# A two-layer graph network: SyncE fetches three of every 224 gathered tiles row by row, ScalarE copies them in

**Trace summary.** How to read it: one execution, slowest core, us unless ns; L and a number is a source line. 1 busy time by engine, 2 the same in 40 slices (tenths; PEclk the granted TensorE clock), 3 DMA queues, 4 the chain that set the end, 5 groups by cost and what they waited for, 6 DMA issues and landing times. The chain is left out here.

```text
span 8303.2 us, 117907 instructions
## 1 busy us (share of the span) xinstructions
PE 6418.7 (77%) x32330; PEld 5412.8 (65%) x32330; DVE 3578.6 (43%) x10511; ACT 2563.4 (31%) x6546; POOL 6131.7 (74%) x6474
## 2 busy tenths in 40 slices
PE   4667777777777777888878878887888888888877
PEld 2667676776677767777766656665666666666655
DVE  7776555534555434333333333333333333333333
ACT  2554444434444434444421111111111111111111
POOL 3777777777777777777757777777777777777776
PEclk6555555555555555555578888888888888888888
DMA  4333333333333333333322232222222322322232
GB/s 115 71 71 69 63 63 63 63 63 62 63 63 63 63 63 73 81 78 81 83 74 77 82 84 81 82 82 84 82 82 83 84 80 83 84 81 80 84 84 75
DMA packets 481465, 631.67 MB, mean 76 GB/s; under 512 B 247111, under 2 KB 323534, under 8 KB 480348
## 3 DMA queue, kind: packets, MB, share of 16 engines
q0 software_dynamic: 206336, 427.94, 21.1%
q1 hardware_dynamic: 223408, 170.62, 8.9%
q10 hardware_dynamic: 51116, 25.89, 1.1%
HBM read 598.06 MB, written 25.90 MB: 75 GB/s over the span
## 5 line engine op out<-in xcount | busy, mean ns | idle before, releaser
L477 POOL DMA_INDIRECT at_rows_all<-hv,dst_i x3224 | 3051.7, 947 | 1106.8 <-issue 965.8
L1482 POOL DMA_INDIRECT co_h_src<-h,co_src_i x3224 | 3054.4, 947 | 1037.1 <-issue 1001.1
L837 PE MATMUL at_ps_agg<-at_shares_uw,at_rows_all 128*128 128x80 f32 x6448 | 1548.8, 419 | 993.1 <-DVE at_shares_uw L607 991.6
L837 PEld LDWEIGHTS at_ps_agg<-at_shares_uw,at_rows_all 128*128 128x128 f32 x6448 | 1397.4, 319 | 1133.6 <-DVE at_shares_uw L607 1115.9
L1547 DVE TENSOR_TENSOR co_msg<-co_ps_f,co_h_src 128x512 f32<-128x512 f32 x806 | 557.5, 692 | 2594.3 <-issue 1214.2
L1692 ACT ACTIVATE co_hid<-co_ps_hid,co_b_sb 128x512 f32<-128x512 f32 x806 | 553.9, 687 | 3365.6 <-PE co_ps_hid L1625 3365.4
L1648 PE MATMUL co_ps_agg<-co_share,co_msg 128*128 128x64 f32 x6448 | 957.0, 297 | 737.9 <-DVE co_msg L1547 737.0
L840 PE MATMUL at_ps_agg<-at_shares_uw,at_ones 128*128 128x80 f32 x6448 | 1492.2, 410 | 0.0
L950 ACT ACTIVATE at_ps_z<-at_shares_uw,at_rows_all 128x80 f32<-128x80 f32 x3224 | 871.1, 316 | 1975.8 <-DMA at_rows_all<-hv,dst_i 1752.8
L1633 PEld LDWEIGHTS co_ps_f<-co_w_sb,co_hid 128*128 128x128 f32 x6448 | 1163.1, 225 | 412.8 <-issue 355.3
L840 PEld LDWEIGHTS at_ps_agg<-at_shares_uw,at_ones 128*128 128x128 f32 x6448 | 1421.1, 323 | 0.0
(11 more groups left out here) (168 smaller groups left out, 3138.1 us busy)
## 6 DMA issues: line engine op xcount, KB each, us to landing
co_at<-in_attr SPq DMA_DIRECT2D x403, 256.0 KB
at_rows_all<-hv,dst_i POOLq DMA_INDIRECT x3224
co_h_src<-h,co_src_i POOLq DMA_INDIRECT x3224
at_shares_uw<-u_d SPq DMA_DIRECT2D x934, 40.0 KB, 2.9
hv<-at_rows_all ACTq DMA_DIRECT2D x14, 458.5 KB, 5.8
at_rows_all<-in_xT SPq DMA_DIRECT2D x14, 448.0 KB, 4.5
at_keys<-in_x SPq DMA_DIRECT2D x14, 448.0 KB
x<-at_sign_row ACTq DMA_DIRECT2D x14, 448.0 KB, 3.2
```

What stands on the lines that cost most here:

```text
L477: pool.indirect_dma_start(rows[j][:, t, :], None, hv[:, :], bass.IndirectOffsetOnAxis(e["dst_i"][:, n * UNIT + t:n * UNIT + t + 1], 0)).th ...
L837: nc.tensor.matmul(sums_of(n)[:, 0, t // each], rows[j][:, t, 0:D], share[q][:, t, :], start=t % each == 0, stop=t % each == each - 1)
L1482: pool.indirect_dma_start(h_src[q][:, t, :], None, h1[:, :], bass.IndirectOffsetOnAxis(src_i[q][:, t:t + 1], 0)).then_inc(gathered[2 * q + ...
```

**Starting point.**

| what | value |
|---|---|
| median of 3 runs | 8305.96 us |
| profiled execution, its time | 8304.86 us |
| profiled execution, its span | 8303.2 us |
| PE busy | 6418.7 us (77%) |
| PE weight loads | 5412.8 us (65%) |
| DVE (VectorE) busy | 3578.6 us (43%) |
| ACT (ScalarE) busy | 2563.4 us (31%) |
| POOL (GpSimd) busy | 6131.7 us (74%) |

**Computes.**

```python
C = 0.5 * (jnp.cos(edge_weight * (jnp.pi / CUTOFF)) + 1.0)
Wf = jnp.tanh(edge_attr @ W_f1 + b_f1) @ W_f2 + b_f2
Wf = Wf * C[:, None]
h = x @ W_in
msg = h[src] * Wf                       # the gather of h by edge
agg = jax.ops.segment_sum(msg, dst, num_segments=n_nodes)
out = jnp.tanh(agg @ W_out + b_out)
return out @ W_lin + b_lin              # then layernorm(x + this)
```

**Change tried.** In turns 4, 9 and 13 of each of the 12 groups GpSimd leaves out the last tile of the second step. SyncE loads the tile's 128 indices into one partition, reads them four at a time into registers and issues one DMA of one row (512 bytes) for each. ScalarE waits for the 128 rows, copies them into `h_src[1]` and counts `rows_taken`, which VectorE waits for and which frees the buffer for the next group. The loads of the attributes go from SyncE to ScalarE, behind the tanh of every second unit. GpSimd's turns run in the same loops as the other engines'.

```diff
...
 LINE_RISE, LINE_LAG = 55.8, 150.0
 LINE1_RISE, LINE1_LAG = 31.0, 132.0
 FINISH_AT, FINISH_TURNS = 22, 14
+BY_SP_AT = (4, 9, 13)
+BY_SP = len(BY_SP_AT)
 NODE_PARTS = [(NB * u, NB, 0) for u in range(NODE_STEPS - 1)] + [(NODE_BLOCKS - NB, 3, 0), (NODE_BLOCKS - 4, 4, 3)]
 LAST_PART = len(NODE_PARTS) - 1
 NUMBERED = 21
...
         attr_in, gathered = [sem(f"attr_in{q}") for q in range(2)], [sem(f"gathered{j}") for j in range(4)]
         ids_ready, hid_done, hid_ready, filtered, share_ready, msg_ready, summed, added = (
             sem(n) for n in ("ids_ready", "hid_done", "hid_ready", "filtered", "share_ready", "msg_ready", "summed", "added"))
+        row_ids, rows_by_sp = [[one(f"{n}{m}", s, d) for m in range(BY_SP)]
+                               for n, s, d in (("row_ids", [1, P], I32), ("rows_by_sp", [P, D], FP32))]
+        row_ids_in, rows_taken, rows_in = sem("row_ids_in"), sem("rows_taken"), [sem(f"rows_in{m}") for m in range(BY_SP)]
         out_weights_in, x1_in, pe_finished, dve_finished, act_finished, stored, shifted = (
             sem(n) for n in ("out_weights_in", "x1_in", "pe_finished", "dve_finished", "act_finished", "stored", "shifted"))
         block = ctx.enter_context(nc.Block())
...
             with engine.Fori(0, GROUPS) as g:
                 step = finish(g, g * (2 * FINISH_TURNS) + 2 * FINISH_AT)
                 for i in range(FINISH_TURNS):
-                    turn(g * FINISH_TURNS + (FINISH_AT + i), False, False)
+                    by_sp = (g, BY_SP_AT.index(i)) if i in BY_SP_AT else None
+                    turn(g * FINISH_TURNS + (FINISH_AT + i), False, False, by_sp,
+                         g * (16 * (UNIT * FINISH_TURNS - BY_SP)) + 16 * (UNIT * (FINISH_AT + i + 1) - sum(at <= i for at in BY_SP_AT)))
                     next(step, None)
                 for _ in step:
                     pass
             step = finish(GROUPS, 2 * AFTER)
             for it in range(AFTER, TURNS):
-                turn(it, False, it == TURNS - 1)
+                turn(it, False, it == TURNS - 1, None, 16 * (UNIT * (it + 1) - GROUPS * BY_SP))
                 if it == SHORT_AT:
                     for _ in step:
                         pass
...
             for tile, array in ((wo[:], w_out), (wl[:], w_lin), (bo[:], b_out), (bl_row[:], b_lin), (bl[:], b_lin.to_broadcast([P, D]))):
                 sp.dma_start(tile, array).then_inc(out_weights_in, 16)
 
-            def turn(it, first, end):
-                for q in range(1 if end else 2):
-                    sp.wait_ge(hid_done, it * 4 + 2 * q - 2)
-                    load(it, q)
-
-            def finish(g, steps):
+            def load_x1(g):
                 sp.wait_ge(dve_finished, g * 5 + 1)
                 sp.dma_start(xs[:, cols_of(g)], rows_of(x1, g)).then_inc(x1_in, 16)
                 if isinstance(g, int) and g == LAST_PART - 1:
                     sp.dma_start(xs[:, cols_of(LAST_PART)], rows_of(x1, LAST_PART)).then_inc(x1_in, 16)
-                yield
-
-            turns(sp, turn, finish)
+
+            def gather_rows(g, m):
+
+                sp.wait_ge(rows_taken, g * BY_SP + m + 1)
+                tile = (g * FINISH_TURNS + (FINISH_AT + BY_SP_AT[m])) * (2 * TS) + (2 * TS - 1)
+                sp.dma_start(row_ids[m][:], src_flat[bass.ds(tile * P, P)].unsqueeze(0)).then_inc(row_ids_in, 16)
+                sp.wait_ge(row_ids_in, g * (16 * BY_SP) + 16 * m + 16)
+                sp.sem_inc(c["gates_passed"], 1)
+                for r in range(0, P, 4):
+                    four = [sp.alloc_register(name=f"row{m}_{r + k}") for k in range(4)]
+                    sp.load(four, row_ids[m][0:1, r:r + 4])
+                    for k in range(4):
+                        node = sp.snap(four[k], min_val=0, max_val=NODES_P - 1)
+                        sp.dma_start(rows_by_sp[m][r + k:r + k + 1, :], h1[bass.ds(node, 1), :]).then_inc(rows_in[m], 16)
+                    for k in range(4):
+                        sp.free_register(four[k])
+
+            with sp.Fori(0, GROUPS) as g:
+                load_x1(g)
+                for m in range(BY_SP):
+                    gather_rows(g, m)
+            for g in range(GROUPS, LAST_PART):
+                load_x1(g)
 
         @block.gpsimd
         def _(pool):
-            def turn(it, first, end):
+            def turn(it, first, end, by_sp=None, landed=None):
                 for q in range(1 if end else 2):
                     gate(pool, c, ids_ready, it * 2 + q + 1)
                     if not first:
                         gate(pool, c, msg_ready, it * 4 + 2 * q - 2)
-                    for t in range(TS):
+                    for t in range(TS - 1 if by_sp and q else TS):
                         pool.indirect_dma_start(h_src[q][:, t, :], None, h1[:, :],
                                                 bass.IndirectOffsetOnAxis(src_i[q][:, t:t + 1], 0)
                                                 ).then_inc(gathered[2 * q + t // UNIT], 16)
             turn(0, True, False)
-            with pool.Fori(1, TURNS - 1) as it:
-                turn(it, False, False)
-            turn(TURNS - 1, False, True)
+            turns(pool, turn, lambda g, steps: iter(()))
 
         @block.vector
         def _(dve):
...
                 if part == 3:
                     last.then_inc(added, 1)
 
-            def turn(it, first, end):
+            def turn(it, first, end, by_sp=None, landed=None):
                 for j in range(2 if end else 4):
                     n, r = it * 4 + j, j // 2
                     dve.wait_ge(filtered, n + 1)
-                    dve.wait_ge(gathered[j], it * (16 * UNIT) + 16 * UNIT)
+                    dve.wait_ge(gathered[j], landed if j == 3 and landed is not None else it * (16 * UNIT) + 16 * UNIT)
+                    if by_sp and j == 3:
+                        g, m = by_sp
+                        dve.wait_ge(rows_taken, g * BY_SP + m + 1 + BY_SP)
                     reached(dve, summed, n - 1)
                     nc.vector.tensor_tensor(msg[j % 2][:], ps_f[j % 2][:], h_src[r][:, (j % 2) * UNIT:(j % 2 + 1) * UNIT],
                                             ALU.mult).then_inc(msg_ready, 1)
...
         @block.scalar
         def _(act):
             act.wait_ge(weights_in, 48)
-
-            def turn(it, first, end):
+            act.sem_inc(rows_taken, BY_SP)
+
+            def turn(it, first, end, by_sp=None, landed=None):
                 for j in range(2 if end else 4):
                     n = it * 4 + j
                     act.wait_ge(hid_done, n + 1)
                     reached(act, filtered, n - 1)
                     nc.scalar.activation(hid[j % 2][:], ps_hid[j % 2][:], ACT.Tanh, bias=b1_sb[:, 0:1]).then_inc(hid_ready, 1)
+                    if j % 2 and not end and not (isinstance(it, int) and it == TURNS - 2 and j == 3):
+                        act.dma_start(at[j // 2][:], attr[bass.ds((it * 2 + 2 + j // 2) * P, P), :]).then_inc(attr_in[j // 2], 16)
+                if by_sp:
+                    g, m = by_sp
+                    act.wait_ge(rows_in[m], g * (16 * P) + 16 * P)
+                    act.wait_ge(msg_ready, it * 4)
+                    nc.scalar.activation(h_src[1][:, TS - 1, :], rows_by_sp[m][:], ACT.Copy).then_inc(rows_taken, 1)
+
             def finish(g, steps):
                 yield
                 act.wait_ge(pe_finished, g * 2 + 1)
```

More of the change, by code:

```diff
@@ L1356, in _, with convolve @@
                 act.wait_ge(stored[q], 32 * HALF)
-def convolve(nc, c, e, attr, w1, b1, w2, b2, h1, aggT, x1, w_out, b_out, w_lin, b_lin, out):
+def convolve(nc, c, e, src_flat, attr, w1, b1, w2, b2, h1, aggT, x1, w_out, b_out, w_lin, b_lin, out):
     with ExitStack() as ctx:
@@ L2104, in _, with network @@
                 last.then_inc(act_out, 1)
-def network(nc, x, xT, src, dst, weight, attr, kernel, kernelT, att, w1, b1, w2, b2, w_in, w_out, b_out,
+def network(nc, x, xT, src, src_flat, dst, weight, attr, kernel, kernelT, att, w1, b1, w2, b2, w_in, w_out, b_out,
             w_lin, b_lin, out):
@@ L2138, in network @@
         with nc.If(fits == 1):
-            convolve(nc, c, e, attr, w1, b1, w2, b2, h1, aggT, x1, w_out, b_out, w_lin, b_lin, out)
+            convolve(nc, c, e, src_flat, attr, w1, b1, w2, b2, h1, aggT, x1, w_out, b_out, w_lin, b_lin, out)
         nc.restore_sems(free)
@@ L2168 @@
         "x": xp, "xT": xp.T,
-        "src": by_tile(src, N_NODES), "dst": by_tile(dst, N_NODES), "weight": by_tile(edge_weight, 0),
+        "src": by_tile(src, N_NODES), "src_flat": padded(src, EDGES_P, N_NODES), "dst": by_tile(dst, N_NODES), "weight": by_tile(edge_weight, 0),
         "attr": attr.reshape(STEPS * P, TS * P // 2),
```

**Estimate beforehand.** The prediction took GpSimd's issue of gathers in layer 1 to bound the kernel: 8306 us, less 45 for 36 gathers, plus 3 for turns TensorE can't follow, gives 8264 us, between 8248 and 8310 us.

**Effect.** Change in run time: -0.53%.

The changed kernel takes 8260.05 us, the median of 4 runs (8256.38 to 8260.83), against 8307.8 us for the kernel before, also the median of 4 (8303.15 to 8316.66). The ratio is 0.9947, with a 95% interval of 0.9935 to 0.9959: 0.5% faster.

A forecast was written before the change was run, and what follows sets the result against it.

The forecast's parts named there:

- The main cause: Layer 1: 36 gathers taken off GpSimd at 1.26 us each save 45 us, all on the path.
- The bound: Layer 1: GpSimd's issue of gathers sets the pace, with only 2.2 us waiting for messages; TensorE and VectorE do not.
- price of a gather: GpSimd in layer 1: busy time plus its own issue gap, (3023.1 + 991.3) / 3191, is 1.26 us a gather.
- SyncE's pace: SyncE's row transfers: 0.40 us a row, about 0.65 us a load, 72 us a tile, 228 us a group, under 278.
- The lead: SyncE may run nearly a group ahead, so ScalarE should find its rows landed.
- The 3 us taken back: Single turns where TensorE, at its lower clock, can't follow a shorter turn: 3 us added to the time.
- The way to the slower side: SyncE takes 300 us a group, ScalarE and everything behind wait: about 8522 us; slower by over 0.2% had chance 0.18.
- a row at 0.75 us: Slower case on SyncE: single-row transfers queue behind each other or need more register work, costing 0.75 us each.

**Why the prediction was right.**

**The main cause.** Layer 1 is as long as GpSimd's chain of gather issues, one every 1.25 us, and the change takes 36 links out of it: 36 x 1.25 = 45 us. The time fell by 47.8 us (8307.8 to 8260.05; by the 95% interval of the ratio, 34 to 54 us), and between GpSimd's first and last gather of layer 1 the two traces differ by 46.9 us. Three kernels show it by parts. With the unrolled turns and the attribute loads on ScalarE, but no row fetched by SyncE, the kernel took 8306.37 us, the time of before. With the rows fetched and copied but GpSimd still gathering everything it took 8304.38 us, the same. With the 36 gathers left out and a single load each in place of the rows it took 8256.59 us (8247.29 to 8264.31), the time of the change within its spread. Only leaving out the gathers moves the time.

**The bound.** The prediction took GpSimd for the pace because it waited only 2.2 us for VectorE's messages in the whole of layer 1 and had a fixed gap of its own between gathers. That held: after the change it waits 0.8 us and is as busy in each stretch as before. Its price of a gather, 1.26 us, came out right in part by luck: the idle time that it divided has 43.9 us before layer 1's first gather in it, and leaves out the 33.5 us of waiting for indices. From start to start the trace of before gives 4046.5 / 3223 = 1.256 us. Busy shares alone would have put TensorE (77%) ahead of GpSimd (74%).

**SyncE's pace.** The estimate was 2.25 us for a load of four indices and four row transfers, 72 us a tile and 228 us a group. Measured are 73.4 us a tile and 231 us a group, with the load of the residual rows. That it came so close is partly luck, as its two terms were off in opposite directions: the load was put at 0.65 us and is shown with 0.556, a row at 0.40 us and takes (73.4 / 32 - 0.556) / 4 = 0.43 with its register work. The Trainium skill (Perfetto Trace Analysis, DMA Instruction — HWDGE (DVE, Sync)) says that the time shown of such an instruction runs only until the sequencer is free, not until the data has moved. By that, the 0.225 us shown for a row transfer do not hold the wait for the row to land. The traces agree: in the kernel with four tiles in place of three a group, where ScalarE waits for the rows, its copy began at 6184.84 us, 1.4 us after SyncE had issued the tile's last row (6110.07 + 73.41), while SyncE itself needs only 0.57 us from one row to the next.

**The lead.** "SyncE may run nearly a group ahead" is the step that missed. SyncE can't start a group's rows before VectorE has finished the group before, since the load of the residual rows stands ahead of them in its program and waits for VectorE (817.6 us in all). So it rests 43 us a group on average, and in the group read here it had issued its first tile 107 us before ScalarE copied it, 0.4 of a group of 277 us. That was enough here, and ScalarE never waited.

**The 3 us taken back** for turns in which TensorE can't follow did not show: GpSimd's wait for messages did not grow (2.2 us before, 0.8 after). Its wait for indices did, from 33.8 to 54.0 us, but in the kernel without rows, where no turn is shorter, it is 51.9 us, too. The 3 us are the term with nothing behind it, though runs that spread over some us can't tell 3 us apart.

**The way to the slower side**, SyncE too slow for a group and ScalarE and all behind it waiting, was named rightly as a mechanism. With four tiles a group SyncE needs 308.9 us where GpSimd needs 275, ScalarE waits 640.2 us for rows, and the kernel took 8517.24 us. At three tiles the condition is not met, by the 43 us a group that SyncE rests. The cause named for it, a row at 0.75 us, did not come about: a row takes 0.57 us, its share of the index loads included.

**What to carry to other kernels.**

When one engine issues back to back and waits for nobody, count its instructions. Work taken off it is worth its full pitch (here 1.25 us with the gap, not the 0.94 us of busy time), and here work put on an engine that rests cost nothing measurable until that engine's own turn was longer than the pace of the first. Add up the helper's turn beforehand, with its waits in order: three tiles, 231 us in all, fit into 277 us and gave 0.5%, a fourth made the kernel 2.5% slower than it was at first. A lead only delays such a shortfall; it does not pay for it.

**What the hardware showed that was not expected.**

- A one-row transfer with its address from a register is shown with 0.225 us on SyncE, less than the 0.29 to 0.35 us of the small loads at fixed addresses in the kernel before. A load of four registers from one SBUF row takes 0.556 us at the median, more than two transfers.
- 384 row transfers in each 277 us did not slow GpSimd's gathers: 944 ns at the median with them, without them, and before.
- Row by row, SyncE needs 0.57 us for 512 bytes, 73.4 us a tile, where GpSimd needs 1.25 us for the same tile. The exchange pays because SyncE had time to spare: with the attribute loads on ScalarE and no rows the kernel took the time of before, 8306.37 us, and with the rows SyncE still rests 43 us a group.
